# Causal attention: even and odd heads in the two row halves of the TensorE array, and one maximum instruction over two PSUM banks

### Which function is being tuned?

```python
q = (x @ wq + bq).reshape(B, S, H, hd).transpose(0, 2, 1, 3)   # k, v alike; B, S, H, hd = 4, 2048, 16, 16
scores = jnp.einsum('bhqd,bhkd->bhqk', q, k) / jnp.sqrt(jnp.float32(hd))
scores = jnp.where(causal[None, None, :, :], scores, neg)
attn = jax.nn.softmax(scores, axis=-1)
out = jnp.einsum('bhqk,bhkd->bhqd', attn, v)
...
x = x + _L0_attn_ref(_layernorm(x, axis=-1), ...)
x = x + _L0_ffn_ref(_layernorm(x, axis=-1), ...)
```

### What was edited?

The stack shrinks from four parts to three (high x high, high x low, low x high) plus the two rows of the maximum: 50 partitions. Even heads lie in partitions 0 to 63, odd heads in 64 to 127, so that two heads share a buffer plane. Each score and maximum matmul reads 48 or 50 partitions of one half. The products' masks and V's matmuls stay as they were. Where two cells lie in banks 0 and 1 and have the same widths, one maximum instruction reads both; bank 2 has its own. The loads become twelve DMAs of half the size for eight, the fills of ones and zeros shrink, and the row maxima are loaded in two DMAs for one.

```diff
+HALF = P // 2
+PAIRS_G = G // 2
+KMAX = 3 * HD
+KSCORE = KMAX + 2
+Q_STACK, K_STACK = (0, 0, 1), (0, 1, 0)
...
-KMAX = P - 2
-KSCORE = P
...
+def max_ops():
+
+    ops, y = [], 0
+    while y < NI:
+        two = WIDE and y % BANKS % 2 == 0 and y % BANKS + 1 < BANKS and CELLS[y][0] == "chunk"
+        two = two and CELLS[y][:3] == CELLS[y + 1][:3] and widths(y) == widths(y + 1)
+        ops.append((y, y + 1) if two else (y,))
+        y += len(ops[-1])
+    return ops
...
-        q_st = [sb(f"q{k}", [KSCORE, G, S], F32R) for k in range(2)]
-        k_st = [sb(f"k{k}", [KSCORE, G, S], F32R) for k in range(2)]
+        q_st = [sb(f"q{k}", [P, PAIRS_G, S], F32R) for k in range(2)]
+        k_st = [sb(f"k{k}", [P, PAIRS_G, S], F32R) for k in range(2)]
...
-        ps_m = [ctx.enter_context(nc.psum_tensor(f"at_psm{m}", [P, TILE], F32)) for m in range(BANKS)]
+        ps_m = ctx.enter_context(nc.psum_tensor("at_psm", [P, BANKS, TILE], F32))
...
+                        for h, i, first, width in segments:
+                            r = i * G + h
+                            ins = dve.tensor_reduce(part[:, j, r:r + (many - 1) * apart + 1:apart, c],
+                                                    ps_m[:, bank:bank + many, first:first + width], AX_X, ALU.max)
+                    ins.then_inc(item_done, 1)
...
-                for h in (2 * half, 2 * half + 1):
-                    ins = pe.matmul(ps_s[half][:, h % 2, first:], k_st[k][:, h, kb * P:(kb + 1) * P],
-                                    q_st[k][:, h, j * TILE + first:(j + 1) * TILE], start=True, stop=True)
+                for a in range(2):
+                    stack = slice(a * HALF, a * HALF + KSCORE)
+                    ins = pe.matmul(ps_s[half][:, a, first:], k_st[k][stack, half, kb * P:(kb + 1) * P],
+                                    q_st[k][stack, half, j * TILE + first:(j + 1) * TILE], start=True, stop=True)
...
+            def cell(n, k, pair, y):
+                bank = ps_m[:, y % BANKS]
+                if y >= BANKS:
+                    pe.wait_ge(item_done, n * NOPS + READ[y - BANKS])
...
-                    ins = pe.matmul(ps_m[y % BANKS][:, first:first + width], q_st[k][0:KMAX, h, query:query + P],
-                                    k_st[k][0:KMAX, h, c * TILE:c * TILE + width], start=True, stop=c < j)
+                    query, stack = (j * BLOCKS + i) * P, slice(h % 2 * HALF, h % 2 * HALF + KMAX)
+                    ins = pe.matmul(bank[:, first:first + width], q_st[k][stack, h // 2, query:query + P],
+                                    k_st[k][stack, h // 2, c * TILE:c * TILE + width], start=True, stop=c < j)
```

More of the change, by code:

```diff
@@ L378, with max_cells @@
 BANKS = 3
-KMAX = P - 2
-KSCORE = P
-def max_items():
-    items = []
+WIDE = True
+def max_cells():
+    cells = []
     for j in reversed(range(TILES_B)):
[L389 to L395, removed]
+        cells += [("chunk", j, j, [(h, 3, 0, 4 * P)]) for h in range(G)]
+        cells += [("chunk", j, j, [(h, 2, 0, 3 * P), (h, 0, 3 * P, P)]) for h in range(G)]
+        for h in range(2):
+            pair = [(h, 1, 0, 2 * P), (h + 2, 1, 2 * P, 2 * P)]
+            cells += [("chunk", j, j, [x]) for x in pair] if (j, h) == (0, 1) else [("chunk", j, j, pair)]
@@ L396, in max_items @@
         for c in reversed(range(j)):
-            items += [("chunk", j, c, [(h, i, 0, TILE)]) for i in range(BLOCKS) for h in range(G)]
+            cells += [("chunk", j, c, [(h, i, 0, TILE)]) for i in range(BLOCKS) for h in range(G)]
     for j in range(TILES_B):
[L399 to L407, removed]
@@ L408, with widths @@
-LAST_CHUNK = {max(y for y, x in enumerate(ITEMS) if x[0] == "chunk" and x[1] == j): j for j in range(TILES_B)}
-assert NI % BANKS == 0
+        last = max(y for y, x in enumerate(cells) if x[0] == "chunk" and x[1] == j)
+        cells.insert(min(last + 1 + LATER, len(cells)), ("rows", j))
+    return cells
+CELLS = max_cells()
+NI = len(CELLS)
+assert NI % BANKS == 0
+def widths(y):
+    return [x[3] for x in CELLS[y][3]]
+def max_ops():
[6 more added lines that the diff above has]
+    return ops
@@ L410, with cell_plan @@
+LAST_CHUNK = {max(y for y, x in enumerate(CELLS) if x[0] == "chunk" and x[1] == j): j for j in range(TILES_B)}
+OPS = max_ops()
+NOPS = len(OPS)
+EARLY = next(op[-1] + 1 for op in OPS if op[0] >= CELLS.index(("rows", TILES_B - 1)) + EXTRA)
+READ = [o + 1 for o, cells in enumerate(OPS) for _ in cells]
 RECIPROCALS = 20
-def item_plan():
-    items = [(0, y) for y in range(EARLY, NI)] + [(1, y) for y in range(EARLY)]
+def cell_plan():
+    cells = [(0, y) for y in range(EARLY, NI)] + [(1, y) for y in range(EARLY)]
+    share = {y: len(op) for op in OPS for y in op}
@@ L419, in vector_time @@
     def vector_time(y):
-        return 900 if ITEMS[y][0] == "rows" else TILE + 120
+        if CELLS[y][0] == "rows":
+            return 900
+        return sum(x[3] for x in CELLS[y][3]) + 144 * len(set(widths(y))) / share[y]
     pieces = [TILE - first + P for _, _, first in UNITS for _ in range(3)]
-    whole, plan, at, done, spent = sum(vector_time(y) for _, y in items), [], 0, 0, 0
+    whole, plan, at, done, spent = sum(vector_time(y) for _, y in cells), [], 0, 0, 0
     for w in pieces:
@@ L426, in item_plan @@
         piece = []
[L427 to L430, removed]
+        while done < len(cells) and spent <= whole * at / sum(pieces):
+            for _ in range(share[cells[done][1]]):
+                piece.append(cells[done])
+                spent += vector_time(cells[done][1])
+                done += 1
         plan.append(piece)
-    assert done == len(items)
+    assert done == len(cells)
     return plan
@@ L505, in attend @@
         ident16 = sb("ident16", [P, P], BF16)
-        part = sb("part", [P, TILES_B, G, BLOCKS, TILES_B])
+        part = sb("part", [P, TILES_B, BLOCKS * G, TILES_B])
         row_max = sb("row_max", [P, G, BLOCKS])
@@ L519, in attend @@
         pool_made = sem("pool_made")
-        DVE_MADE, EVEN_MADE, ALL_MADE = 4, 3, 5
+        DVE_MADE, MASK_MADE, POOL_MADE = 5, 2, 4
         landed = [[sem(f"landed{k}{c}") for c in range(TILES_B)] for k in range(2)]
@@ L537, in attend @@
         block = ctx.enter_context(nc.Block())
-        QUARTER = 8 * 16
+        QUARTER = 2 * (len(Q_STACK) + len(K_STACK)) * 16
         MAX_STEPS = 4
@@ L545, in load_quarter @@
             rows = bass.ds(n * (G * HD), G * HD)
[L546 to L549, removed]
+            for stack, parts, slots in ((q_st[k], (q_hi, q_lo), Q_STACK), (k_st[k], (k_hi, k_lo), K_STACK)):
+                for a in range(2):
+                    for slot, part_n in enumerate(slots):
+                        first = a * HALF + slot * HD
+                        sp.dma_start(stack[first:first + HD, :, cols].bitcast(F32),
+                                     parts[part_n][rows, cols].rearrange("(p a r) n -> a r p n", a=2, r=HD)[a]).then_inc(landed[k][c], 16)
         def load_v(sp, n, k):
@@ L561, in store_maxima @@
                 nth = n * TILES_B + (TILES_B - 1 - j)
-                done = n * NI + (ITEMS.index(("rows", j)) + 1)
+                done = n * NOPS + READ[CELLS.index(("rows", j))]
                 wait_apart(sp, item_done, done, passed_sp)
@@ L566, in store_maxima @@
                 wait_apart(sp, rows_saved, nth * 16 + 16 * (TILES_B + 1), passed_sp)
-                sp.dma_start(q_st[k][KMAX:KSCORE, :, j * TILE:(j + 1) * TILE].bitcast(F32),
-                             m_all[rows, :].rearrange("(a h i) n -> a h (i n)", a=2, h=G)).then_inc(rows_landed[j], 16)
+                for a in range(2):
+                    sp.dma_start(q_st[k][a * HALF + KMAX:a * HALF + KSCORE, :, j * TILE:(j + 1) * TILE].bitcast(F32),
+                                 m_all[rows, :].rearrange("(l p a i) n -> a l p (i n)", l=2, a=2, i=BLOCKS)[a]).then_inc(rows_landed[j], 16)
             def next_quarter(n, k, c):
@@ L622, in group @@
                     load_v(sp, n + 2, k)
+            sp.wait_ge(init, DVE_MADE)
             for n in range(2):
+                if n == 1:
+                    sp.wait_ge(pool_made, POOL_MADE)
                 for c in reversed(range(TILES_B)):
@@ L627, in _ @@
                 load_v(sp, n, n)
-            sp.wait_ge(init, DVE_MADE)
-            sp.wait_ge(pool_made, ALL_MADE)
             store_maxima(0, 0, 3)
@@ L650, in _ @@
             pool.wait_ge(pool_made, 2)
[L651 to L656, removed]
+            for a in range(2):
+                pool.memset(k_st[1][a * HALF + 2 * HD:(a + 1) * HALF].bitcast(F32), 1.0).then_inc(pool_made, 1)
+            pool.wait_ge(pool_made, POOL_MADE)
             with pool.Fori(0, GROUPS) as n:
@@ L703, in _ @@
             dve.tensor_copy(ident16[:], ident[:]).then_inc(init, 1)
-            dve.memset(q_st[0][4 * HD:, :, :].bitcast(F32), 0.0).then_inc(init, 1)
+            for a in range(2):
+                dve.memset(k_st[0][a * HALF + 2 * HD:(a + 1) * HALF].bitcast(F32), 1.0).then_inc(init, 1)
```

(77 more changed lines are left out.)

### What does the profiler show before the change?

How to read it: one execution, slowest core, us unless ns; L and a number is a source line. 1 busy time by engine, 2 the same in 40 slices (tenths; PEclk the granted TensorE clock), 3 DMA queues, 4 the chain that set the end, 5 groups by cost and what they waited for, 6 DMA issues and landing times. The chain is left out here.

```text
span 3529.3 us, 60870 instructions
## 1 busy us (share of the span) xinstructions
PE 3294.7 (93%) x19008; PEld 2223.8 (63%) x19008; DVE 2595.7 (74%) x5407; ACT 1502.1 (43%) x1911; POOL 507.1 (14%) x485
## 2 busy tenths in 40 slices
PE   6868999999999999999999999869999999999999
PEld 5644554554555555555555555458888888888888
DVE  7866776776777767777777777277777777777776
ACT  2312555555555555555555565622322222222221
POOL 5660100000010100000001000142111111111110
PEclk9976999999999999999999999989999999999999
DMA  5895322313322331331232231120000010010100
GB/s 188 290 242 78 52 45 49 61 30 56 55 42 43 54 66 33 55 55 35 51 55 44 47 50 40 36 72 25 25 31 26 28 40 25 25 31 25 38 12 13
DMA packets 190208, 200.26 MB, mean 57 GB/s; under 512 B 27952, under 2 KB 127664, under 8 KB 189872
## 3 DMA queue, kind: packets, MB, share of 16 engines
q1 hardware_dynamic: 189872, 196.06, 25.2%
HBM read 126.76 MB, written 69.21 MB: 56 GB/s over the span
## 5 line engine op out<-in xcount | busy, mean ns | idle before, releaser
L729 DVE TENSOR_REDUCE at_part<-at_psm 128x1 f32<-128x512 f32 (+2 forms) x1936 | 1242.5, 682 | 416.9 <-PE at_psm L784 295.3
L673 ACT ACTIVATE at_probs<-at_pss 128x1024 f32<-128x1024 f32 (+3 forms) x1280 | 1100.8, 896 | 915.5 <-PE at_pss L766 912.4
L784 PE MATMUL at_psm<-at_k,at_q 126*128 126x512 f32 (+3 forms) x2560 | 956.5, 421 | 35.2 <-DMA at_k<-k_lo 25.9
L766 PE MATMUL at_pss<-at_q,at_k 128*128 128x512 f32 (+3 forms) x2560 | 768.4, 386 | 74.4 <-DMA at_q<-m_all 50.9
L784 PEld LDWEIGHTS at_psm<-at_k,at_q 126*128 126x128 f32 x2560 | 486.2, 197 | 538.4 <-DVE at_part L729 385.6
L804 PE MATMUL at_pso<-at_probs,at_v 128*32 128x512 f32 (+3 forms) x5120 | 608.0, 547 | 0.1
L766 PEld LDWEIGHTS at_pss<-at_q,at_k 128*128 128x128 f32 x2560 | 459.7, 195 | 177.7 <-issue 67.8
L1031 ACT ACTIVATE fe_silu<-fe_psg 128x512 f32<-128x512 f32 x256 | 153.1, 598 | 896.2 <-PE fe_psu L1254 895.9
L664 POOL TENSOR_SCALAR_AFFINE_SELECT at_probs<-at_probs 128x512 f32<-128x512 f32 x256 | 163.2, 637 | 1857.7 <-ACT at_probs L673 1857.7
L1254 PE MATMUL fe_psg<-fe_x2s,fe_w_ex 128*128 128x512 f32 x1536 | 406.3, 399 | 20.9 <-DVE fe_h_f L1141 11.5
L1254 PE MATMUL fe_psu<-fe_x2s,fe_w_ex 128*128 128x512 f32 x1536 | 402.3, 396 | 0.0
(11 more groups left out here) (118 smaller groups left out, 1782.0 us busy)
## 6 DMA issues: line engine op xcount, KB each, us to landing
v_all<-pr_v SPq DMA_DIRECT2D x64, 256.0 KB, 4.2
at_q<-q_hi SPq DMA_DIRECT2D x128, 128.0 KB, 3.8
at_q<-q_lo SPq DMA_DIRECT2D x128, 128.0 KB, 4.9
at_k<-k_hi SPq DMA_DIRECT2D x128, 128.0 KB, 5.8
at_k<-k_lo SPq DMA_DIRECT2D x128, 128.0 KB, 6.2
at_v<-v_all SPq DMA_DIRECT2D x64, 256.0 KB, 3.9
pr_x<-in_L_attn_x_dram SPq DMA_DIRECT2D x16, 512.0 KB, 4.3
q_hi<-pr_qk_h SPq DMA_DIRECT2D x16, 512.0 KB, 2.8
```

The source lines that it names most:

```text
L673: act.activation(probs[u % RING][:, 2 * half:2 * half + 2, first:], ps_s[half][:, :, first:], ACT.Exp, scale=HD ** -0.5).then_inc(exp_read ...
L729: dve.tensor_reduce(part[:, j, h:h + len(segments), i, c], ps_m[y % BANKS][:, first:first + len(segments) * width].rearrange("p (a n) -> p ...
L766: ins = pe.matmul(ps_s[half][:, h % 2, first:], k_st[k][:, h, kb * P:(kb + 1) * P], q_st[k][:, h, j * TILE + first:(j + 1) * TILE], start= ...
L784: ins = pe.matmul(ps_m[y % BANKS][:, first:first + width], q_st[k][0:KMAX, h, query:query + P], k_st[k][0:KMAX, h, c * TILE:c * TILE + wid ...
```

### How fast was the old version?

| what | value |
|---|---|
| time, median of 3 runs (lowest to highest) | 3528.35 us (3518.43 to 3529.47) |
| span of the profiled execution | 3529.3 us |
| that execution's own time | 3529.47 us |
| TensorE busy (PE) | 3294.7 us, 93% |
| its weight loads (PEld) | 2223.8 us, 63% |
| VectorE busy (DVE) | 2595.7 us, 74% |
| ScalarE busy (ACT) | 1502.1 us, 43% |
| share of the DMA engines, main queue | 25.2% |

### Faster or slower?

Change in run time: +11.3%.

The kernel with the change took 3918.93 us (3901.66 to 3955.52, four runs) against 3528.11 us before: a ratio of 1.113, interval 1.107 to 1.119. It is 391 us slower. The page after and the lines of this kernel are of its quickest execution, 3901.66 us.

A forecast was written before the change was run, and what follows sets the result against it. Off the diagonal the limit was to pass from TensorE to VectorE: 384 units times 0.5 us save about 195 us, diagonal gains perhaps offset by masks, start and loads at most 10 us, giving 3325 us, range 3190 to 3510.

The forecast's parts named there:

- Pairs run side by side: Off the diagonal, two matmuls in different row halves overlap; a score pair costs about 0.25 us, giving back about 0.4 us.
- VectorE becomes the limit off the diagonal, and a unit goes from 3.07 to 2.55 us: Off the diagonal, VectorE needs 2.37 us a unit, 2.55 us with bank refills; 384 units save about 195 us.
- Full-height mask matmuls stand between the halves and may cost as much: On the diagonal, paired scores gain about 4 us a group, but mask matmuls between the halves may cost as much.
- The clock falls where TensorE has gaps: TensorE's gaps lower the granted clock; groups take some 14 us longer, 3750 us in all; chance of slower 0.17.
- The wide maximum instruction: In VectorE's reductions, a wide instruction saves the fixed part of about 0.08 us once in three banks.
- Start and loads move by 10 us at most: At the kernel's start and in its loads, time changes by 10 us at most.

### Why was the prediction wrong?

The prediction was 3325 us with 0.78 for faster; the kernel took 3919 us, far outside its range.

The main cause: on the diagonal, a full-height mask matmul stands behind every half-height maximum matmul (a "cell"), and this costs TensorE twice, by gaps at each change of height and by the granted clock, which fell from a mean of 0.98 to 0.75 in attention. Without the mask matmuls the changed kernel took 3362 us, 557 us less; the kernel before lost only 51 us by the same cut. So 506 us, or 32 us a group, hang on masks beside half-height cells, more than the whole loss of 391 us.

Point by point (a group is four heads, one of 16, and a unit is 512 queries against 128 keys of them):

- **Pairs run side by side.** Right. Two matmuls in different halves started 0.01 us apart, and with the masks left out of both kernels the change gains 3475 - 3362 = 113 us.
- **VectorE becomes the limit off the diagonal, and a unit goes from 3.07 to 2.55 us.** The direction was right, the size too large. At the full clock a unit with four cells took 2.70 us, and VectorE was busy for 3.81 of 4.00 us around one of them. That is 0.37 us instead of 0.5 us a unit, or 142 us instead of 195 us for 384 units, had all run at the full clock; at the low clock a unit took 4.16 us, longer than before the change.
- **"Full-height mask matmuls stand between the halves and may cost as much", that is, 4 us a group.** This is the step that failed. From a cell over its mask to the next matmul took 0.28 us before and 0.50 us after, in the mean of all at the full clock, so a mask costs 0.22 us more. A group has 64 masks: 14 us, or some 230 us for 16 groups, in gaps alone. The part that the masks' absence frees by letting diagonal cells pair is smaller: a group has 20480 columns there, 512 of them take 0.23 us, so half of them are about 4.6 us a group, 74 us in all. That leaves some 200 us of the 506 for the clock, by subtraction. The granted clock gives an upper bound: attention gave up 550 us with the masks (2200 us at 0.75) and 215 us without (1650 us at 0.87), so at most 335 us.
- **The clock falls where TensorE has gaps.** Named as the way to the other side, with 0.17. The clock did fall, but not by TensorE's waits: it counted as busy for 95% of attention before and after (1764.67 of 1850 us, 2089.22 of 2200 us). What the prediction didn't weigh at all is how many rows the matmuls fill. Cutting only the zero rows of the kernel before, from 126 and 128 to 66 and 68, put all of attention at 0.51, with TensorE busy for 99% of it, and the time at 4829 us; filling each half of the changed kernel with zeros, from 48 and 50 to 62 and 64 rows, raised the clock to 0.84 and took 161 us away. The zero rows that the diff removes as ballast kept the clock up. The price of 3750 us also doesn't follow from its terms: 105 us stretched by 0.4 are 147 us, and a group took 122.6 us before, so 24 us longer and some 3920 us. That this is the measured time is luck, as the cause behind it was another.
- **Few rows alone are not the cause either.** With full-height matmuls added on the diagonal, ahead of half-height ones, there were 2796 changes between half and full height instead of 1973, the clock fell further, to 0.69, and the time rose to 4514 us. That few rows lower the clock is shown; that changes of height do so too is argued from this run and from the one without masks, where the clock rose to 0.87 but diagonal cells could also pair. How the clock's part divides between the two was not separated.
- **The wide maximum instruction** was expected to save a little. With one bank for each instruction and the row halves kept, the kernel took 3713 us: the wide one added 206 us in this kernel. Off the diagonal at the full clock a unit took 2.70 us with either, so the saving is not there; the loss is seen in the clock, 0.81 with the narrow and 0.75 with the wide. Why stays open.
- **Start and loads move by 10 us at most.** The first finished row of tiles came 18 us later. The terms of the sum also give 3528 - 195 = 3333 us; the 8 us down to 3325 us have no term of their own.

### What carries over to other kernels?

Before matmuls are moved into parts of the array, list what runs between them: every full-height matmul in between (here the masks) pays the change of height in both directions, so it is worth moving all of a stretch or none. Zero rows of a contraction are not ballast to be cut without a look at the granted clock; a cut that leaves the order of instructions alone cost this kernel 37%. And read the granted clock by short windows beside the busy time, for an engine that is busy all the time can be running at half its clock.

### What did the runs show that was not expected?

TensorE's clock was at its low level with the engine busy for 10.00 of 10 us, and at the full level in stretches where it was busy for less than 9. Zero rows moved it: 126 and 128 rows gave 0.98 in attention, 66 and 68 rows 0.51, with the same matmuls in the same order. A change between 48-row and 128-row matmuls costs time at the full clock: the step from a mask to the next matmul grew from 0.04 to 0.16 us, and two 512-column matmuls of different height start 0.43 us apart instead of 0.23 us.
